# One instruction of 1024 columns for two heads: the product with the mask, and the copy of turned probabilities

## What was changed

The products of the two heads of a pair become one instruction over both banks of scores, with the mask repeated for the second head, and it signals twice at its end. The two copies of turned probabilities become one instruction over both banks, which waits until both heads are turned and signals twice at its end. The turn of either head now waits for the copy of the whole pair before. Buffers keep their sizes; the two of a pair lie together.

```diff
@@ -1371,6 +1371,9 @@
         def ps(tile):
             return ctx.enter_context(nc.psum_tensor(f"{name}_ps_{tile}", [P, TT, L], F32))
 
+        def ps_pair(tile):
+            return ctx.enter_context(nc.psum_tensor(f"{name}_ps_{tile}", [P, 2, TT, L], F32))
+
         def parts(tile, shape):
             return [sb(f"{tile}_{part}", shape, F32R) for part in ("hi", "lo")]
 
@@ -1401,7 +1404,8 @@
         masks = 2 if cross else 1
         mask_neg = [sb(f"mask_neg{i}", [P, TT, L]) for i in range(masks)]
         mask_add = [sb(f"mask_add{i}", [P, TT, L]) for i in range(masks)]
-        low = [sb(f"low{i}", [P, TT, L]) for i in range(LIVE)]
+        low_pair = [sb(f"low{i}", [P, 2, TT, L]) for i in range(LIVE // 2)]
+        low = [low_pair[i // 2][:, i % 2, :, :] for i in range(LIVE)]
         low_min = [sb(f"low_min{i}", [P, TT]) for i in range(LIVE)]
         prob = [sb(f"prob{i}", [P, TT, L]) for i in range(LIVE)]
         row_sum = [sb(f"row_sum{i}", [P, TT, NH]) for i in range(2)]
@@ -1411,8 +1415,10 @@
         mixedT_parts = parts("mixedT", [P, CT, L])
         res = sb("res", [P, TT, C])
         ps_dense = [ps(f"dense{i}") for i in range(2)]
-        ps_score = [ps(f"score{i}") for i in range(2)]
-        ps_turn = [ps(f"turn{i}") for i in range(2)]
+        ps_scores = ps_pair("score")
+        ps_turns = ps_pair("turn")
+        ps_score = [ps_scores[:, i, :, :] for i in range(2)]
+        ps_turn = [ps_turns[:, i, :, :] for i in range(2)]
         ps_mixed = [ps(f"mixed{i}") for i in range(2)]
         rows = [p[:, :, :].rearrange("p t l -> p (t l)") for p in ps_dense]
 
@@ -1564,10 +1570,11 @@
                         dve.wait_ge(mask_done.sem, mask_done.all(n))
                     else:
                         dve.wait_ge(mask_done.sem, 1)
-                for h in (2 * s, 2 * s + 1):
-                    dve.wait_ge(prob_done.sem, prob_done.at(n, h + 1 - LIVE))
-                    dve.tensor_tensor(low[h % LIVE][:, :, :], ps_score[h % 2][:, :, :], mask_neg[m][:, :, :], ALU.mult)\
-                       .then_inc(masked.sem, 1)
+                dve.wait_ge(prob_done.sem, prob_done.at(n, 2 * s + 2 - LIVE))
+                mask = mask_neg[m][:, :, :].rearrange("p t l -> p (t l)").unsqueeze(1).broadcast_to([P, 2, TT * L])
+                dve.tensor_tensor(low_pair[s % 2][:, :, :, :].rearrange("p h t l -> p h (t l)"),
+                                  ps_scores[:, :, :, :].rearrange("p h t l -> p h (t l)"), mask, ALU.mult)\
+                   .then_inc(masked.sem, 2)
 
             def lowest(n, par, h):
                 m = par if cross else 0
@@ -1774,9 +1781,10 @@
                 r.then_inc(prob_done.sem, 1)
 
             def prob_copy(n, h):
-                act.wait_ge(prob_ps.sem, prob_ps.at(n, h + 1))
+                act.wait_ge(prob_ps.sem, prob_ps.at(n, h + 2))
                 act.wait_ge(mixed_ps.sem, mixed_ps.at(n, h // HC + 1 - TURNED // HC))
-                act.activation(probT[h % TURNED], ps_turn[h % 2][:, :, :], ACT.Copy).then_inc(probT_done.sem, 1)
+                act.activation(split.stage[h % TURNED // 2][:, :], ps_turns[:, :, :, :].rearrange("p h k l -> p (h k l)"),
+                               ACT.Copy).then_inc(probT_done.sem, 2)
 
             def raw_copy(n, g):
                 act.wait_ge(mixed_ps.sem, mixed_ps.at(n, g + 1))
@@ -1813,11 +1821,9 @@
                     if not prev_batch and s == 2:
                         act.wait_ge(split.done.sem, 8)
                     if s >= 2:
-                        for h in (2 * s - 4, 2 * s - 3):
-                            prob_copy(n, h)
+                        prob_copy(n, 2 * s - 4)
                     elif prev_batch:
-                        for h in (2 * s - 4, 2 * s - 3):
-                            prob_copy(n - 1, NH + h)
+                        prob_copy(n - 1, NH + 2 * s - 4)
                     if s in (4, 6):
                         raw_copy(n, s // 2 - 2)
                     if prev_batch and s in (0, 2):
@@ -1848,7 +1854,7 @@
                         src_high(n + 1)
 
             def finish(n):
-                for h in range(NH - 4, NH):
+                for h in (NH - 4, NH - 2):
                     prob_copy(n, h)
                 for g in (2, 3):
                     raw_copy(n, g)
@@ -1903,7 +1909,7 @@
             def turn(n, s):
                 for h in (2 * s, 2 * s + 1):
                     pe.wait_ge(prob_done.sem, prob_done.at(n, h + 1))
-                    pe.wait_ge(probT_done.sem, probT_done.at(n, h - 1))
+                    pe.wait_ge(probT_done.sem, probT_done.at(n, 2 * s))
                     for k in range(TT):
                         for t in range(TT):
                             r = pe.transpose(ps_turn[h % 2][:, k, t * P:(t + 1) * P],
```

## What the kernel has to compute

```python
def attention(q, k, v, mask):
    scores = jnp.einsum('bhqd,bhkd->bhqk', q, k) / jnp.sqrt(jnp.float32(HD))
    scores = scores * mask - 10000.0 * (1.0 - mask)
    probs = jax.nn.softmax(scores, axis=-1)
    return jnp.einsum('bhqk,bhkd->bhqd', probs, v)
```

## The kernel as it stood

| what | us |
|---|---|
| median of 3 runs | 2183.24 (2180.53 to 2186.65) |
| time of the profiled execution | 2189.28 |
| its span in the profile | 2187.2 |
| busy: TensorE (PE) | 1940.9 (89%) |
| busy: VectorE (DVE) | 1577.0 (72%) |
| busy: ScalarE (ACT) | 965.5 (44%) |
| self-attention and cross-attention, first to last score | 975 to 1330 and 1384 to 1751 |

### Profiler output for the unedited kernel

How to read it: one execution, slowest core, us unless ns; L and a number is a source line. 1 busy time by engine, 2 the same in 40 slices (tenths; PEclk the granted TensorE clock), 3 DMA queues, 4 the chain that set the end, 5 groups by cost and what they waited for, 6 DMA issues and landing times. The chain is left out here.

```text
span 2187.2 us, 36299 instructions
## 1 busy us (share of the span) xinstructions
PE 1940.9 (89%) x12938; PEld 1549.1 (71%) x12938; DVE 1577.0 (72%) x2714; ACT 965.5 (44%) x2338; POOL 477.2 (22%) x238
## 2 busy tenths in 40 slices
PE   9888899989997659959999996899999958999998
PEld 7656566666664348857788884777877747999997
DVE  4787888887899657747777774777787747666664
ACT  2322322322222134437777773676777734222231
POOL 0343433433435300010000100101111012222321
PEclk9989899989998779979999997899999969999999
DMA  5444545545445232240000101302111042010000
GB/s 189 103 112 115 125 104 133 124 114 126 112 129 125 60 109 87 77 145 23 30 30 34 45 20 64 127 17 74 58 44 34 20 130 81 21 38 19 19 20 20
DMA packets 67523, 167.08 MB, mean 76 GB/s; under 512 B 9584, under 2 KB 25200, under 8 KB 58544
## 3 DMA queue, kind: packets, MB, share of 16 engines
q1 hardware_dynamic: 63024, 156.93, 25.5%
q10 hardware_dynamic: 4352, 8.39, 1.2%
HBM read 140.14 MB, written 25.17 MB: 76 GB/s over the span
## 5 line engine op out<-in xcount | busy, mean ns | idle before, releaser
L690 POOL TENSOR_TENSOR tm_unit<-tm_unit,tm_kT 128x2040 f32<-128x2040 f32 x64 | 266.5, 4164 | 448.8 <-DVE tm_unit L589 350.3
L582 DVE TENSOR_TENSOR_SCAN tm_unit<-tm_wide,tm_unit 128x512 f32<-128x512 f32 x256 | 291.8, 1202 | 0.7
L1771 ACT ACTIVATE sa_prob<-sa_low,sa_low_min 128x256 f32<-128x256 f32 x256 | 127.0, 498 | 84.2 <-DVE sa_low_min L1577 81.2
L1771 ACT ACTIVATE ca_prob<-ca_low,ca_low_min 128x256 f32<-128x256 f32 x256 | 127.0, 498 | 83.8 <-DVE ca_low_min L1577 78.3
L589 DVE TENSOR_TENSOR tm_unit<-tm_unit,tm_rT 128x2048 f32<-128x2048 f32 x64 | 153.0, 2391 | 0.1
L244 PE MATMUL ff_ps_hid<-ff_lnT_hi,ff_w_hi 128*128 128x256 f32 x512 | 146.8, 287 | 6.9 <-issue 4.4
L1569 DVE TENSOR_TENSOR sa_low<-sa_ps_score,sa_mask_neg 128x512 f32<-128x512 f32 x128 | 82.4, 686 | 89.6 <-PE sa_ps_score L1899 89.5
L246 PE MATMUL ff_ps_hid<-ff_lnT_hi,ff_w_lo 128*128 128x256 f32 x512 | 146.2, 286 | 0.0
L245 PE MATMUL ff_ps_hid<-ff_lnT_lo,ff_w_hi 128*128 128x256 f32 x512 | 145.7, 285 | 0.0
L1569 DVE TENSOR_TENSOR ca_low<-ca_ps_score,ca_mask_neg 128x512 f32<-128x512 f32 x128 | 82.3, 684 | 78.9 <-PE ca_ps_score L1899 78.6
L2213 POOL TENSOR_TENSOR ff_gel<-ff_gel,ff_pre 128x1024 f32<-128x1024 f32 x32 | 77.6, 2424 | 263.0 <-DVE ff_gel L2153 263.0
(11 more groups left out here) (320 smaller groups left out, 5434.9 us busy)
## 6 DMA issues: line engine op xcount, KB each, us to landing
tm_unit<-v_rows SPq DMA_DIRECT2D x64, 1024.0 KB
ff_stage<-in_w SPq DMA_DIRECT2D x16, 512.0 KB, 5.0
tm_x<-in_x SPq DMA_DIRECT2D x8, 512.0 KB, 17.2
tm_res<-in_x SPq DMA_DIRECT2D x8, 512.0 KB, 12.1
x_stage<-tm_res ACTq DMA_DIRECT2D x8, 512.0 KB, 15.8
cm_x<-x_stage SPq DMA_DIRECT2D x8, 512.0 KB, 4.7
cm_res<-x_stage SPq DMA_DIRECT2D x8, 512.0 KB, 3.6
x_stage<-cm_res ACTq DMA_DIRECT2D x8, 512.0 KB
```

What stands on the lines that cost most here:

```text
L582: r = dve.tensor_tensor_scan(buf[:, i, :], decays, buf[:, i, :], 0.0, ALU.mult, ALU.add)
L690: pool.tensor_tensor(buf[:, :, 1:L], buf[:, :, 1:L], kT[par][:, c, 1:L].unsqueeze(1).broadcast_to([P, UW, L - 1]), ALU.mult)\
L1771: r = act.activation(prob[h % LIVE][:, t, :], low[h % LIVE][:, t, :], ACT.Exp, bias=low_min[h % LIVE][:, t:t + 1], scale=-1.0, accum_out=r ...
```

## On the chip

Change in run time: +0.74%.

The kernel became slower. Its median is 2200.59 us (2183.99 to 2210.13, 18 runs) against 2182.26 us (2168.01 to 2196.81, 18 runs) for the kernel before, measured beside it; the ratio is 1.0074, with a 95% interval from 1.0048 to 1.0100. By the ratio that is 16 us, between 10 and 22. In the table of the experiments, one of the 35 runs of the kernel before and one of the 6 with its copy of v earlier were slow runs, over 1.5% above the fastest of their kernel; the ratios leave them out, the medians hold them (without it the 6 have 2142.79).

A forecast was written before the change was run, and what follows sets the result against it. The TensorE was taken to bound the attention stages; 2183.2 us, less 2 at the wait for the copy of v, plus 1 for the joint copy, gave about 2182 us, 8 times in 10 between 2174 and 2188.

The forecast's parts named there:

- the TensorE sets the pace: In both attention stages the TensorE was taken as busy 42.52 of 44 us in a steady batch.
- The size of the joint instructions: At 1024 columns: 1225 ns for a VectorE product from PSUM, 1056 ns for a ScalarE copy from SBUF.
- a pair gains about 0.05 us on the VectorE: Products with the mask: two of 512 columns take 1.28 us, one of 1024 takes 1225 ns, saving about 0.05 us.
- 0.1 to 0.15 us: Saving per batch where the product with the values waits for the copy of v; about 2 us over 16 batches.
- Two sums: Pair counts in the attention stages: 128 per stage for some 14 us gained, 256 in all for 77 us lost.
- The second term: Added 1 us because the joint copy of turned probabilities waits for both heads, while turns had seldom waited for copies.
- The strongest way to the other side: Joint product over two banks with repeated mask exceeds 1225 ns, ending near 2192 us; chance of over 0.3% slower 0.14.

## Review

### Why the prediction was wrong

The forecast was 2182 us, within 0.3% of the kernel before; measured were 2200.59, 0.74% slower.

What held: the TensorE sets the pace in the attention stages (44.1 of 45.6 us of a batch), a change on the other engines counts only where the TensorE waits for them, and the largest such place is the first product with the values, which waits for the ScalarE's copy of the values v. The size of the joint instructions was right too: 1223 ns for the product where 1225 were taken, 1006 ns for the copy where 1056 were.

The step that failed is "a pair gains about 0.05 us on the VectorE". It compared the instructions' durations, 1.28 us for two products with the mask and 1225 ns for one, and left out what comes behind them: the reduce, which adds the other part of the mask and takes the least of each row. Before, the reduce of the first head began 1.20 us after the start of the products, since it needs only the first product and the second ran meanwhile. After, it waits for the joint product and begins 0.20 us behind its end, 1.41 us after its start. A pair loses 0.21 us where it was to gain 0.05. This is the main cause of the measured outcome. With the joint product alone, and the copies as before, the kernel took 2197.08 us against 2180.42, 0.85% more (0.46 to 1.23). With two products as before and only the reduce made to wait for both, it took 2193.79 us, 0.31% more (-0.02 to 0.65).

The runs of one kernel spread with the TensorE's mean granted clock, 2.55 us for every 0.001 of it, and set against a line through the runs of the kernel before, at equal clock, the reduce made to wait costs 10.0 us, the joint product 8.4 and the whole change 8.6. In the profiles, less the time lost to the lower clock, the two attention stages take about 11, 11 and 12 us more than before. So the wait is shown to cost some 10 to 11 us, and at equal clock the joint product and the whole change cost about the same. Why the runs of the joint product, and those of the whole change, had a lower mean clock (0.9363 and 0.9358 against 0.9391; 0.9388 with the reduce made to wait) stays open.

The gain was to be "0.1 to 0.15 us" a batch at the copy of v. The place was right and the sign wrong: three pairs stand ahead of it on the VectorE, and each is 0.21 us longer. In undisturbed batches 0.29 us of it reach the TensorE with the joint product alone (the fourth of the eight steps of a batch takes 8.01 instead of 7.72 us) and 0.38 with the joint copy beside it (8.10). Where a VectorE instruction of 0.17 us falls beside the GpSimd's addition of the bias (2.39 us) and lasts over 2.2, there is no slack left to hide any of it: with the joint product alone the fourth step took 9.12 and 9.13 us in the two batches of self-attention that had this, and in the kernel before 8.35 in the one that had it. The place was also not the only one. The TensorE's turns for the layer norm wait for the VectorE's mixed values, 0.3 us in all before and 4.1 after, and a dense product for the VectorE's split of the source, 3.9 and 5.9. With the copy of v moved ahead of its wait, in the kernel before and in the changed one, the change still cost 12.9 us at equal clock.

Two sums counted the pairs twice over. A stage has 8 batches of 8 pairs, 64 and not 128, so the two stages have 128 and not 256: the gain of 0.05 us a pair comes to some 7 us instead of 14, and 0.3 us lost in each pair to 38 us instead of 77, of which an eighth would have ended near 2187 and not 2192. The forecast of 2182 us does not hang on either.

The second term, 1 us for the joint copy, was looked for in the wrong place. It was the price of turns (the TensorE's transposes of the probabilities) that wait for copies. These waits grew from 1.7 to 3.4 us in each attention, but two copies of which only the first was made to wait for both turned heads, with the turns as before, cost the same as the joint copy, 3.1 us at equal clock. What costs is that the copy waits for the turns: with the joint copy alone it starts 1.12 us after the turn of a pair began instead of 0.63, on the ScalarE, in the chain to the same copy of v. The undisturbed fourth step of a batch then took 8.08 us instead of 7.72; the whole kernel took 2182.38 us, not to be told from the kernel before. The two losses do not add up there, because two chains of nearly equal length meet at that step's exponentials: counted from the third step's score, the exponentials began at 8.72 us before, 0.04 us behind the end of the reduce that they wait for, and by the spacing of its instructions the ScalarE was free for them at about 8.65. The joint product alone puts them at 9.00 and the step at 8.01 us, the joint copy alone at 9.09 and 8.08, both together at 9.09 and 8.10.

The strongest way to the other side was named as a slower joint product. It was not slower; it was later for the one who needs it. The Trainium skill, on the page Perfetto Trace Analysis, section Optimizing Scalar/DVE Operations, says that where these engines are not saturated but cause gaps on others, "breaking up instructions may allow work to be completed sooner". This case's trace agrees, in the other direction: the VectorE was 72% busy, and joining two instructions made the TensorE's waits longer. The Trainium skill's page VectorE: DVE Perf Modes, section Rules for kernel authors, says for chained operations not to fuse them for speed, and to keep their count low rather than that of the semaphores. Here one operation less per pair, with a reduce right behind its producer, took 1.41 us instead of 1.20, and the same two operations with only the wait moved took 1.47, so for this chain the measurement decides against it.

### What to carry to other kernels

Before joining two instructions, look at who reads the first one's result: if it could start, or have its wait covered, while the second was running, the join adds the second one's time or the wait behind it to that reader, and the sum must hold this beside the fixed part saved. Read the idle time in front of the consumer's row, not only the duration of the joined one. Where two chains of nearly the same length meet, look at both: lengthening either one moves the end.

### What the runs showed that was not expected

The reduce that needs the VectorE's product right before it mostly started 0.18 to 0.20 us after that one's end in the trace; where it needed only the product before that one, it started some 0.08 us before the end (at 1.20 us of 1.28). Other instructions that read the result right before them started later by other times: 0.15 us in the layer norm's moments, 0.04 in the copy behind the reciprocal.

Moving the copy of v ahead of the second head's exponentials took the kernel before from 2173.84 to 2148.17 us, 1.3% (0.8 to 1.9): the wait of 1.5 to 1.9 us that every steady batch had there was one of order on the ScalarE and not of work.

In the self-attention of the changed kernel, four batches had a wait of 1.86 us on the TensorE and no other in that step; one was followed by over 3 us at half the clock and three by none. So the price of such a wait varies from batch to batch, and between runs of one kernel the times spread over 30 us.
